# Layer 2's small convolutions on pairs of an even and an odd row

## The chip, the cores and the metric

One Trainium2 chip; the kernel runs on all eight of its cores, each on one image of the batch, with the same program and no exchange between them. The time is the device time of the slowest core in microseconds: 1006.62 us, the median of three runs of the kernel before (1006.21 to 1008.98).

## The reference

Four layers follow each other on an image of 64 channels and 128 x 128 pixels. Each normalises its input, computes on it and adds the result to it. The change lies in layer 2, which computes

```
y  = avgpool(x, 4)                      # 64 x 32 x 32
for i in range(3):                      # block 1, twice the same form:
    h = leaky_relu(conv3x3(y, w1[i]) + b1[i], 0.1)
    y = conv3x3(h, w2[i]) + b2[i] + y
y  = maxpool(y, 2)                      # 64 x 16 x 16
...                                     # block 2: the same three steps at 16 x 16
wt = conv1x1(y, tok_w) + tok_b          # 9 x 64 filters, resized to 128 x 128
out = sum over 3x3 taps of edge_padded(x) * wt
```

All convolutions pad with zeros; everything is float32.

## The kernel before, in words

The program is a row of phases. Each holds one instruction stream per engine, written out by hand with semaphores between them, and ends in a barrier of all engines. Layer 2 is two phases: `layer2_small`, the twelve small convolutions, and `layer2_apply`, the filters and the sum over taps. The averages over 4 x 4 pixels come as sums from layer 1 in the tile `BS`, with the upper half of the image in partitions 0 to 63 (one channel each) and the lower half in 64 to 127.

In `layer2_small` the image keeps these halves. `YP` and `HP` (block 1), `YQ` and `HQ` (block 2) are padded images, 16 or 8 rows in each half. A convolution w (0 to 11; an even one makes the hidden image h, an odd one the sum y) is nine matmuls, one for each tap t, into one PSUM bank: the weights of a tap are a 128 x 128 block with the same 64 x 64 matrix on both halves and zeros elsewhere, and the moving operand is the padded image shifted by the tap, 512 columns in block 1 and 128 in block 2. A float32 matmul shows as two passes in the trace, so a convolution is 18 weight loads and 18 matmuls (line L1468).

After an even convolution ScalarE adds the bias from PSUM (L1456), VectorE applies the leak in SBUF (L1534), and two copies (`fill`, L1495 and L1496) carry the rows next to the seam from one half to the other. After an odd one VectorE adds bias and old y straight from PSUM (L1537) and makes the two copies. Only then may TensorE start the next convolution. Between convolutions 5 and 6 come two maxima for the pooling (L1523, L1525).

Beside this SP's queue loads the weights in twelve transfers (L1443), each with 64-float pieces into the diagonal blocks; VectorE (L1509, L1518) and GpSimd (L1475) clear the zero blocks. GpSimd then clears the tiles of the next phase (L1478, among them `WT`, `g_WT` in the trace) and writes the normalised image into `G` in four pieces (L1484). VectorE copies the table `U` ahead of convolution 9's addition, writes the edges of `G` (`edges`, L1501 to L1507) ahead of convolution 11's, and at the end copies y into `YE` (L1544, L1545), from which the next phase's first matmuls (L1678) read.

`gate` (L38 to L41) is a wait followed by an own instruction that counts a semaphore up.

Of the kernel before, what the change touches and what calls it, by code (L numbers as in the profile page):

```python
# [9 lines left out]
ALU = mybir.AluOpType  # L10
# [3 lines left out]
C = 64  # L14
# [1363 lines left out]
def layer2_small(nc, R, BS, norm, WP, image, k):  # L1378
# [10 lines left out]
    NWP = 6  # L1389
    R1, R2 = S1 // 2, S2 // 2  # L1390
    with phase(nc) as named, ExitStack() as ctx:
# [8 lines left out]
        WTS = WP[:, 0:12 * TAPS * 2, :].rearrange("p n c -> p (n c)").rearrange("p (w t c) -> p w t c", w=12, t=TAPS)  # L1400
        bias = sb("bias", [128, 12])
        YP = sb("YP", [128, R1 + 2, S1 + 2])
        HP = sb("HP", [128, R1 + 2, S1 + 2])
        YQ = sb("YQ", [128, R2 + 2, S2 + 2])
        HQ = sb("HQ", [128, R2 + 2, S2 + 2])
# [3 lines left out]
        cleared = [sem("cleared%d" % h) for h in range(2)]  # L1409
        weights_loaded = [sem("weights_loaded%d" % w) for w in range(NWP)]  # L1410
        padded = sem("padded")
        scale_ready = sem("scale_ready")
        inner_ready = sem("inner_ready")
        halo_ready = sem("halo_ready")
        conv_done = sem("conv_done")
        hid_ev = sem("hid_ev")
        maxed = sem("maxed")
        passed = sem("passed")
# [8 lines left out]


        convs = [(w, (YP, HP)[w % 2], (HP, YP)[w % 2], R1, S1) for w in range(6)]
        convs += [(w, (YQ, HQ)[w % 2], (HQ, YQ)[w % 2], R2, S2) for w in range(6, 12)]  # L1430

        def filled(w):
            return w + 1 + (w >= 6)

        def psum(w, r, n):
            return P[:, w % 2, 0:r * n].rearrange("p (r w) -> p r w", r=r)

        @block.sync
        def _(sp):
            sp.dma_start(bias[:], k["bias2"]).then_inc(const_loaded, 16)  # L1440
            for w in range(NWP):
                for h in range(2):
                    sp.dma_start(WTS[64 * h:64 * h + 64, 2 * w:2 * w + 2, :, 64 * h:64 * h + 64].rearrange("p a t c -> p (a t) c"),  # L1443
                                 k["blocks"][:, 2 * w * TAPS:(2 * w + 2) * TAPS]).then_inc(weights_loaded[w], 16)
# [12 lines left out]

        @block.tensor
        def _(pe):
            for w, s, _, r, n in convs:  # L1460
                if w % 2 == 0:
                    pe.wait_ge(weights_loaded[w // 2], 32)
                    for h in range(2):
                        pe.wait_ge(cleared[h], w // 2 + 1)

                pe.wait_ge(halo_ready, filled(w))
                for t in range(TAPS):
                    mm = nc.tensor.matmul(psum(w, r, n), WTS[:, w, t, :], s[:, t // 3:t // 3 + r, t % 3:t % 3 + n],  # L1468
                                          start=t == 0, stop=t == TAPS - 1)
                mm.then_inc(conv_done, 1)  # L1470

        @block.gpsimd
        def _(pool):
            for w in range(NWP):
                nc.gpsimd.memset(WTS[64:128, 2 * w:2 * w + 2, :, 0:64], 0.0).then_inc(cleared[1], 1)  # L1475
            gate(pool, cleared[1], NWP, passed)
# [11 lines left out]
        def _(dve):  # L1488
            v = nc.vector

            def fill(ins, step, d, r):

                ins.then_inc(inner_ready, 1)
                dve.wait_ge(inner_ready, step)
                v.tensor_copy(d[0:64, r + 1, :], d[64:128, 1, :])  # L1495
                v.tensor_copy(d[64:128, 0, :], d[0:64, r, :]).then_inc(halo_ready, 1)  # L1496

# [10 lines left out]

            v.memset(WTS[0:64, 0:2, :, 64:128], 0.0).then_inc(cleared[0], 1)  # L1509
            for t in (YP, HP, YQ, HQ):  # L1510
                v.memset(t[:, :, :], 0.0).then_inc(padded, 1)
            dve.wait_ge(padded, 4)
            dve.wait_ge(const_loaded, 16)
            v.tensor_scalar(SC16[:, :], norm[:, 0:1], 1.0 / 16, None, ALU.mult).then_inc(scale_ready, 1)
            dve.wait_ge(scale_ready, 1)
            fill(v.tensor_scalar(YP[:, 1:1 + R1, 1:1 + S1], BS[:, :, :], SC16[:, 0:1], norm[:, 1:2], ALU.mult, ALU.add), 1, YP, R1)
            for w in range(1, NWP):
                v.memset(WTS[0:64, 2 * w:2 * w + 2, :, 64:128], 0.0).then_inc(cleared[0], 1)  # L1518
            for w, _, d, r, n in convs:
                if w == 6:  # L1520
                    yi = YP[:, 1:1 + R1, 1:1 + S1]
                    dve.wait_ge(inner_ready, filled(5) + 1)
# [3 lines left out]
                if w == 9:  # L1526
                    dve.wait_ge(tables_loaded, 16 * len(tables))
                    v.tensor_copy(U[:, :, :], U32[:, :, :]).then_inc(u_ready, 1)
# [744 lines left out]
```

## Time and profile before

| | |
|---|---|
| median of the runs | 1006.62 us |
| profiled execution | 1005.82 us |
| its span, slowest core (core 0) | 1004.0 us |
| spans of the eight cores | 998.1 to 1004.0 us |
| mean granted clock of TensorE, core 0 | 0.918 |
| busy, share of the span: TensorE, VectorE, ScalarE, GpSimd | 81%, 67%, 37%, 36% |

All times are microseconds from the start of the span of the core named. A row of a timeline gives the start, the duration (of several instructions together where x says more than one), engine, line, operation, tiles, and in brackets how long the engine was idle before and what ended it. PEld is TensorE's weight load, which overlaps its matmuls. The granted clock (PEclk) is a share of 2.4 GHz: 1.00 is the upper of two levels, 0.50 the lower, 1.2 GHz; values between are means over a stretch.

### The profile page before, as it was taken

What the parts mean: (1) busy time and instruction counts of PE and PEld (TensorE: products, weight loads), DVE (VectorE), ACT (ScalarE), POOL (GpSimd) and SP (SyncE); (2) the same over time, 40 slices, a digit from 0 to 9 for tenths busy, and PEclk for the clock granted to TensorE, in tenths of its full rate; (3) what the DMA queues carried; (4) which work ended last, traced back from release to release, by engine and by line L of the source; (5) the groups of instructions that cost most, each with busy time, mean ns of one, the idle gap of its engine ahead of it and who ended that gap; (6) DMA issues with size and microseconds to landing.
All of it is one profiled execution on the core that took longest, in us unless ns stands there. A gap on an engine that the chain in (4) does not pass through costs nothing. (4 is left out here: it accounts for less than half of the span.)

```text
span 1004.0 us, 12590 instructions; the slowest of 8 cores (998.1 to 1004.0 us)
## 1 busy us (share of the span) xinstructions
PE 814.7 (81%) x4436; PEld 614.9 (61%) x4442; DVE 676.0 (67%) x1069; ACT 374.3 (37%) x586; POOL 358.4 (36%) x256
## 2 busy tenths in 40 slices
PE   0488898999784889999997854787659999599995
PEld 0376798999743668787775632334414443499982
DVE  2788639559246878899988537301589998299616
ACT  2488835761048944432332111000361111288000
POOL 0000000000000027888886554600288886284005
PEclk9999899899976999999998876899999999799788
DMA  9000000000262000000000004800341111300005
GB/s 186 1 1 1 1 1 1 1 1 1 50 150 64 1 1 0 1 1 1 1 1 1 1 1 58 108 1 0 111 158 29 43 42 44 118 1 2 2 1 168
DMA packets 38751, 33.97 MB, mean 34 GB/s; under 512 B 18753, under 2 KB 36385, under 8 KB 37058
## 3 DMA queue, kind: packets, MB, share of 16 engines
q1 hardware_dynamic: 36914, 32.69, 13.6%
q10 hardware_dynamic: 1776, 0.47, 0.3%
q8 instruction: 37, 0.61, 0.2%
q14 instruction: 24, 0.20, 0.1%
HBM read 24.76 MB, written 4.19 MB: 29 GB/s over the span
## 5 line engine op out<-in xcount | busy, mean ns | idle before, releaser
L1150 POOL TENSOR_TENSOR b_ACC<-b_ACC,b_PROD 128x1016 f32<-128x1016 f32 (+3 forms) x69 | 154.4, 2238 | 418.9 <-DVE b_PROD L1284 408.8
L321 ACT ACTIVATE a_D<-a_LINE,a_COORD 128x512 f32<-128x512 f32 x192 | 119.0, 709 | 49.1 <-PE a_P L389 32.0
L1118 PE MATMUL b_P<-b_G,b_W3P 128*128 128x512 f32 (+1 forms) x300 | 97.4, 407 | 13.7 <-DVE b_PROD L1284 7.9
L543 DVE TENSOR_SCALAR a_D<-a_D 128x1024 f32<-128x1024 f32 x96 | 66.6, 694 | 56.1 <-ACT a_D L321 56.1
L389 PEld LDWEIGHTS a_P<-a_D 128*128 128x128 f32 x768 | 90.7, 194 | 18.9 <-DVE a_D L543 15.3
L389 PE MATMUL a_P<-a_D 128*128 128x128 f32 x768 | 95.6, 281 | 6.5 <-DVE a_D L543 5.2
L406 PE MATMUL a_P<-lines,a_XT 128*128 128x128 f32 x768 | 90.5, 283 | 11.3 <-DVE lines L549 11.3
L406 PEld LDWEIGHTS a_P<-lines,a_XT 128*128 128x128 f32 x768 | 90.0, 200 | 12.4 <-issue 12.4
L1764 DVE TENSOR_TENSOR WP<-d_P,g_G 128x512 f32<-128x512 f32 x144 | 90.6, 684 | 4.3 <-DMA lines<-in_x_dram 3.1
L1727 POOL TENSOR_TENSOR WP<-WP 128x512 f32<-128x512 f32 x64 | 80.6, 1271 | 19.9 <-DVE WP L1764 19.1
L1700 PE MATMUL d_P<-WP,ident 128*128 128x512 f32 x160 | 81.8, 595 | 0.6 <-POOL WP L1727 0.5
L1118 PEld LDWEIGHTS b_P<-b_G,b_W3P 128*128 128x128 f32 x300 | 57.9, 196 | 29.5 <-issue 15.7
L1284 DVE SCALAR_TENSOR_TENSOR b_PROD<-b_P,b_b3m,lines 128x1016 f32<-128x1016 f32 (+5 forms) x51 | 61.8, 1214 | 21.0 <-PE b_P L1118 20.8
L1080 PE MATMUL b_P<-b_G,b_WFP 128*128 128x512 f32 x192 | 64.2, 417 | 14.4 <-POOL b_GL L1132 14.4
L1020 PE MATMUL b_P<-b_G,b_W0P 128*128 128x512 f32 (+1 forms) x204 | 65.7, 411 | 5.4 <-ACT b_W0P L906 5.1
L2071 DVE RECIPROCAL f_RT<-f_RT 128x512 f32<-128x512 f32 x16 | 53.5, 3343 | 15.4 <-ACT f_RT L2024 15.4
L549 DVE COPY lines<-a_P 128x512 f32<-128x512 f32 x96 | 63.5, 692 | 0.0
L1253 DVE SCALAR_TENSOR_TENSOR b_P<-lines,b_w,b_P 128x1016 f32<-128x1016 f32 (+5 forms) x51 | 61.8, 1212 | 0.2
L1118 PE MATMUL b_P<-b_GL,b_W3P 128*128 128x512 f32 (+1 forms) x150 | 61.0, 407 | 0.0
L1080 PEld LDWEIGHTS b_P<-b_G,b_WFP 128*128 128x128 f32 x192 | 38.0, 201 | 24.7 <-issue 15.8
L954 ACT ACTIVATE b_W0P<-lines,b_st 64x1024 fp32r<-64x1024 f32 x16 | 18.4, 1150 | 87.5 <-DVE lines L1293 84.0
L1020 PEld LDWEIGHTS b_P<-b_G,b_W0P 128*128 128x128 f32 x204 | 40.3, 201 | 15.1 <-issue 5.5
(318 smaller groups left out, 1389.2 us busy)
## 6 DMA issues: line engine op xcount, KB each, us to landing
WP<-in_w_pairs_dram SPq DMA_DIRECT2D x4, 2080.0 KB, 13.2
a_D<-in_x_dram SPq DMA_DIRECT2D x8, 512.0 KB, 14.2
lines<-in_x_dram SPq DMA_DIRECT2D x8, 512.0 KB, 14.7
lines<-lines SPq DMA_DIRECT2D x128, 32.0 KB, 3.4
out_dram<-lines SPq DMA_DIRECT2D x4, 1024.0 KB, 5.5
WP<-in_blocks_dram SPq DMA_DIRECT2D x12, 288.0 KB, 7.1
a_XT<-in_interp_dram SPq DMA_DIRECT2D x1, 768.0 KB, 8.1
b_ACC<-in_w_dram SPq DMA_DIRECT2D x1, 576.0 KB, 5.9
```

Of the source, the lines that this page charges most:

```text
L321: ins = nc.scalar.activation(D[:, g % UN, m].rearrange("p r w -> p (r w)"), LINE[:, m].rearrange("p r w -> p (r w)"), ACT.Abs, bias=COORD[ ...
L389: mm = nc.tensor.matmul(P[:, ROWS[g % 4], 128 * r:128 * r + 128], D[:, g % UN, 0, r, :], D[:, g % UN, 1, r, :], start=True, stop=True)
L406: mm = nc.tensor.matmul(P[:, 3, 0:128], XT[:, y].rearrange("p v c -> p (v c)"), R[:, y, :], start=y == 0, stop=y == W - 1)
L543: v.tensor_scalar(flat(g), flat(g), 1.0, 1.0, ALU.min, ALU.subtract).then_inc(tents_ready, 1)
L549: v.tensor_copy(out, rows).then_inc(rows_evicted, 1)
L1020: mm = nc.tensor.matmul(P[:, m % 2, 0:n * W], W0P[:, w, x, :], window((G, GL)[g], r0, n, x), start=first, stop=last)
L1080: mm = nc.tensor.matmul(P[:, c % 2, :], WFP[:, w, x, :], window((G, GL)[g], TR * c, TR, x), start=x == i == 0, stop=x == NX - 1 and i == 2)
L1118: mm = nc.tensor.matmul(P[:, 2 + 2 * (s % 2) + u, 0:m * W], W3P[:, w, t, :], (G, GL)[g][:, r0 + TR * u:r0 + TR * u + m, 1:1 + W], start=i ...
L1150: nc.gpsimd.tensor_tensor(acc(p)[:, rr, cc], acc(p)[:, rr, cc], part, ALU.add).then_inc(added, 1)
L1700: mm = nc.tensor.matmul(P[:, 4 + n % 2, :], ident[:, :], PROD[:, (n * TAPS + f) % NS], start=g == 0, stop=g == GROUPS.n - 1)
L1727: nc.gpsimd.tensor_tensor(PROD[:, f % NS], PROD[:, f % NS], PROD[:, s % NS], ALU.add).then_inc(added, 1)
L1764: v.tensor_tensor(PROD[:, s % NS], bank(s % 4), tile(G, n, t // 3, t % 3), ALU.mult).then_inc(prod_ready, 1)
```

## The change

The image is now kept in pairs of rows: partitions 0 to 63 hold the even row of a pair and 64 to 127 the odd one, 16 pairs in block 1 and 8 in block 2. The hidden image is offset by one row, so it has 17 (9) pairs: the odd row of one pair with the even row of the next. With that a 3 x 3 convolution of two output rows reads just two pairs, and takes six blocks (two pairs, three columns) in place of nine; three of the four 64 x 64 parts of each block are filled. They are laid out by the host (`row_pairs`, already used for layer 1, sets the unused parts to zero), so the clears of the weights go and a transfer of 384 KB per convolution brings whole rows.

Each convolution is cut into two runs of pairs of rows, chunk 0 up to `FIRST[w]` and chunk 1 the rest, in separate PSUM banks, each with its own semaphore counts. A run of the next convolution waits only for the evictions that hold its rows (`gate` on `hid_ev` and `sum_ev`); `FIRST` falls from convolution to convolution so that chunk 0 never needs chunk 1's last rows. ScalarE applies bias and leak together from PSUM (Prelu, alpha 0.1), with an own small instruction for the one-half rows at the top and the bottom. The halo copies go. The first y is written by VectorE (low rows) and ScalarE (high rows) together. The pooling takes one maximum along a row and two between the halves. Convolution 11 is evicted straight into `YE`; two one-row copies remain. `edges` moves to just behind the pooling, the copy of `U` behind convolution 7. GpSimd clears HP, YQ and HQ and then does what it did. The biases are SP's second transfer.

```diff
-    NWP = 6
+    NCV = 12
+    NX = 6
     R1, R2 = S1 // 2, S2 // 2
+    FIRST = (10, 9, 9, 8, 8, 7, 6, 5, 5, 4, 4, 3)
...
+        def chunk(w, u):
+            last = tiles(w)[2] + (1 - w % 2)
+            return (0, FIRST[w]) if u == 0 else (FIRST[w], last)
+        def psum(w, u):
+            a, b = chunk(w, u)
+            n = tiles(w)[3]
+            return P[:, 2 * (w % 2) + u, 0:(b - a) * n].rearrange("p (r w) -> p r w", w=n)
...
+            for w in range(NCV):
+                sp.dma_start(WTS[:, w], k["blocks"][:, w]).then_inc(weights_loaded[w], 16)
+                if w == 0:
+                    sp.dma_start(bias[:], k["bias2"]).then_inc(const_loaded, 16)
...
+            act.wait_ge(scale_ready, 1)
+            act.wait_ge(y_cleared, 1)
+            for q in range(2):
+                nc.scalar.activation(YP[64 * q:64 * q + 64, 1 + R1 // 2:1 + R1, 1:1 + S1], BS[64:128, q::2, :], ACT.Identity,
+                                     bias=norm[64:128, 1:2], scale=SC16[64:128, 0:1]).then_inc(high_rows, 1)
             act.wait_ge(const_loaded, 16)
-            for w, _, d, r, n in convs[0::2]:
-                act.wait_ge(conv_done, w + 1)
-                nc.scalar.activation(d[:, 1:1 + r, 1:1 + n], psum(w, r, n), ACT.Identity, bias=bias[:, w:w + 1]).then_inc(hid_ev, 1)
+            act.wait_ge(guards_cleared, 3)
+            for w in range(0, NCV, 2):
+                _, h, r, n = tiles(w)
+                for u in range(2):
+                    a, b = chunk(w, u)
+                    act.wait_ge(conv_done, 2 * w + u + 1)
+                    got = psum(w, u)
+                    if a == 0:
+                        nc.scalar.activation(h[64:128, 0, 1:1 + n], got[64:128, 0], ACT.Prelu, bias=bias[64:128, w:w + 1], alpha=0.1)
+                    if b == r + 1:
+                        nc.scalar.activation(h[0:64, r, 1:1 + n], got[0:64, r - a], ACT.Prelu, bias=bias[0:64, w:w + 1], alpha=0.1)
+                    a0, b0 = max(a, 1), min(b, r)
+                    nc.scalar.activation(h[:, a0:b0, 1:1 + n], got[:, a0 - a:b0 - a], ACT.Prelu, bias=bias[:, w:w + 1], alpha=0.1
+                                         ).then_inc(hid_ev, 1)
...
+            for w in range(NCV):
+                y, h, r, n = tiles(w)
+                src = h if w % 2 else y
+                pe.wait_ge(weights_loaded[w], 16)
+                for u in range(2):
+                    a, b = chunk(w, u)
+                    if w == 0:
+                        gate(pe, low_rows, 2, passed)
+                        gate(pe, high_rows, 2, passed)
+                    elif w == 6:
+                        gate(pe, pooled_ready, 2, passed)
+                    elif w % 2:
+                        gate(pe, hid_ev, w + u, passed)
+                    else:
+                        gate(pe, sum_ev, w - 2 + u + 1, passed)
+                    for x in range(NX):
+                        o, dx = x // 3, x % 3
+                        mm = nc.tensor.matmul(psum(w, u), WTS[:, w, x, :], src[:, a + o:b + o, dx:dx + n],
+                                              start=x == 0, stop=x == NX - 1)
+                    mm.then_inc(conv_done, 1)
...
-            for w in range(NWP):
-                nc.gpsimd.memset(WTS[64:128, 2 * w:2 * w + 2, :, 0:64], 0.0).then_inc(cleared[1], 1)
-            gate(pool, cleared[1], NWP, passed)
+            for t in (HP, YQ, HQ):
+                nc.gpsimd.memset(t[:, :, :], 0.0).then_inc(guards_cleared, 1)
+            gate(pool, guards_cleared, 3, passed)
...
+            def pool_pairs():
+                dve.wait_ge(sum_ev, 6)
+                yi = YP[:, 1:1 + R1, 1:1 + S1]
+                v.tensor_tensor(MX[:, :, :], yi[:, :, 0:S1:2], yi[:, :, 1:S1:2], ALU.max).then_inc(maxed, 1)
+                dve.wait_ge(maxed, 1)
+                dve.wait_ge(guards_cleared, 3)
+                for q in range(2):
+                    v.tensor_tensor(YQ[64 * q:64 * q + 64, 1:1 + R2, 1:1 + S2], MX[0:64, q::2, :], MX[64:128, q::2, :], ALU.max
+                                    ).then_inc(pooled_ready, 1)
+            v.tensor_scalar(SC16[:, :], norm[:, 0:1], 1.0 / 16, None, ALU.mult).then_inc(scale_ready, 1)
+            v.memset(YP[:, :, :], 0.0).then_inc(y_cleared, 1)
+            dve.wait_ge(scale_ready, 1)
+            dve.wait_ge(y_cleared, 1)
+            for q in range(2):
+                v.tensor_scalar(YP[64 * q:64 * q + 64, 1:1 + R1 // 2, 1:1 + S1], BS[0:64, q::2, :], SC16[0:64, 0:1], norm[0:64, 1:2],
+                                ALU.mult, ALU.add).then_inc(low_rows, 1)
...
+            for w in range(1, NCV, 2):
+                y, _, r, n = tiles(w)
+                if w == NCV - 1:
+                    dve.wait_ge(image_cleared, 5)
+                for u in range(2):
+                    a, b = chunk(w, u)
+                    dve.wait_ge(conv_done, 2 * w + u + 1)
+                    if w < NCV - 1:
+                        e = y[:, 1 + a:1 + b, 1:1 + n]
+                        v.scalar_tensor_tensor(e, psum(w, u), bias[:, w:w + 1], e, ALU.add, ALU.add).then_inc(sum_ev, 1)
+                        continue
+                    for q in range(2):
+                        half = slice(64 * q, 64 * q + 64)
+                        ins = v.scalar_tensor_tensor(YE[0:C, 1 + 2 * a + q:1 + 2 * b:2, :], psum(w, u)[half], bias[half, w:w + 1],
+                                                     y[half, 1 + a:1 + b, 1:1 + n], ALU.add, ALU.add)
+                    ins.then_inc(sum_ev, 1)
+                if w == 5:
+                    pool_pairs()
+                    edges()
...
+            dve.wait_ge(sum_ev, NCV)
+            v.tensor_copy(YE[0:C, 0, :], YE[0:C, 1, :])
+            v.tensor_copy(YE[0:C, S2 + 1, :], YE[0:C, S2, :]).then_inc(edges_ready, 1)
...
-    k["blocks"] = np.stack([a[f"L2_conv_{b}_w{j}"][n].transpose(1, 2, 3, 0).reshape(C, TAPS, C) for b, n, j in convs], 1
-                           ).reshape(C, -1, C)
+    k["blocks"] = np.stack([row_pairs(a[f"L2_conv_{b}_w{j}"][n].transpose(1, 2, 3, 0)) for b, n, j in convs], 1)
```

## Rows read from the trace of the kernel before

**Rows 1.** windows of core 0 by stage; columns: length, PE, PEld, DVE, ACT, POOL, PEclk, DMA

```profile
652.00:660.00 8.00, 7.94 (x18) 3.28 (x18) 0.00 (x0) 0.02 (x1) 0.00 (x0) 1.00 0.00 0
...
661.90:671.60 9.70, 9.64 (x18) 3.88 (x18) 0.02 (x1) 0.00 (x0) 0.00 (x0) 0.82 0.00 0
...
694.90:714.00 19.10, 13.56 (x108) 12.51 (x108) 5.30 (x23) 1.11 (x3) 0.00 (x0) 1.00 0.00 1
```

**Rows 2.** timeline of core 0: the start of layer 2, work of all engines

```profile
617.11 0.33 SPq L1440 DMA_DIRECT2D c_bias<-in_bias_dram  x1
...
621.48 1.00 DVE L1495 COPY c_YP<-c_YP 64x34 f32<-64x34 f32 x1
...
623.63 0.96 POOL L1478 MEMSET lines<- 128x1024 f32 x1 [0.15 <-POOL WP L1475]
...
623.98 10.29 PE L1468 MATMUL c_P<-c_YP,WP 128*128 128x512 f32 x18 [10.15 <-DMA WP<-in_blocks_dram]
...
625.32 8.74 POOL L1478 MEMSET g_WT<- 128x10368 bf16 x1
...
634.84 8.57 POOL L1484 TENSOR_SCALAR g_G<-lines,norm 128x2048 f32<-128x2048 f32 x4 [0.29 <-POOL g_YE L1481]
```

**Rows 3.** timeline of core 0: convolution 2 and its hand-over to convolution 3

```profile
651.98 7.97 PE L1468 MATMUL c_P<-c_YP,WP 128*128 128x512 f32 x18 [1.34 <-DVE c_YP L1496]
...
659.98 0.69 ACT L1456 ACTIVATE c_HP<-c_P,c_bias 128x512 f32<-128x512 f32 x1 [24.92 <-PE c_P L1468]
...
661.43 0.18 DVE L1495 COPY c_HP<-c_HP 64x34 f32<-64x34 f32 x1
...
661.85 9.69 PE L1468 MATMUL c_P<-c_HP,WP 128*128 128x512 f32 x18 [1.91 <-DVE c_HP L1496]
```

**Rows 4.** timeline of core 0: pooling, first small convolution, end of the phase

```profile
692.48 0.75 DVE L1537 SCALAR_TENSOR_TENSOR c_YP<-c_P,c_bias,c_YP 128x512 f32<-128x512 f32 x1 [9.78 <-PE c_P L1468]
...
694.13 0.29 DVE L1525 TENSOR_TENSOR c_YQ<-c_MX 128x128 f32<-128x128 f32 x1
...
694.96 2.25 PE L1468 MATMUL c_P<-c_YQ,WP 128*128 128x128 f32 x18 [2.51 <-DVE c_YQ L1496]
...
697.24 0.37 ACT L1456 ACTIVATE c_HQ<-c_P,c_bias 128x128 f32<-128x128 f32 x1 [15.67 <-PE c_P L1468]
...
713.93 0.35 DVE L1537 SCALAR_TENSOR_TENSOR c_YQ<-c_P,c_bias,c_YQ 128x128 f32<-128x128 f32 x1 [1.01 <-PE c_P L1468]
...
716.46 4.20 PE L1678 MATMUL d_P<-g_tok,g_YE 128*32 128x320 f32 x10 [2.57 <-PEq L58]
```

**Rows 5.** DMA issues by line: KB each, us from issue to landing

```profile
b_PROD<-in_w_dram SPq DMA_DIRECT2D x1, 384.0 KB, 4.7
```

**Rows 6.** lines: the gate's instructions, ScalarE's table load and its leak

```profile
L41 PEldq EVENT_SEMAPHORE  x466: 51/51/2502, 54.0 to 990.0; - x156
...
L943 ACT ACTIVATE b_ACC<-b_ACC 128x1024 f32<-128x1024 f32 (+1 forms) x9 | 8.7, 972 | 20.9 <-POOL b_ACC L1150 13.4 <-POOL b_ACC L1157 7.5
...
L896 ACT ACT_TABLE_LOAD x1 | 1.3, 1283 | 2.8 <-PEq L58 2.8
```

**Rows 7.** core 2: timeline of convolution 6, and a window behind it

```profile
684.97 3.77 PE L1468 MATMUL c_P<-c_YQ,WP 128*128 128x128 f32 x18 [2.51 <-DVE c_YQ L1496]
...
689.00:691.00 2.00, 1.09 (x9) 1.09 (x10) 0.63 (x3) 0.14 (x1) 0.00 (x0) 1.00 0.00 0
```

**Rows 8.** line L1959 and windows of core 0 in layer 3, columns as Rows 1

```profile
L1959 PE MATMUL f_P<-csum,f_T x72: 274/320/416, 924.9 to 936.4; 128*128 128x48 f32 x72
...
926.00:928.00 2.00, 2.00 (x20) 2.00 (x19) 2.00 (x2) 0.59 (x1) 1.27 (x1) 1.00 0.00 0
...
930.00:932.00 2.00, 2.00 (x11) 2.00 (x10) 2.00 (x2) 0.00 (x0) 0.00 (x0) 0.50 0.00 0
...
940.00:942.00 2.00, 2.00 (x38) 2.00 (x36) 0.37 (x1) 1.60 (x3) 0.83 (x1) 1.00 0.05 12
```

**Rows 9.** windows of core 0 at the start of the next phase

```profile
718.00:720.00 2.00, 2.00 (x6) 0.64 (x5) 1.26 (x3) 0.77 (x4) 0.09 (x1) 0.50 0.57 163
```

More of the change, by code:

```diff
@@ L1408, in layer2_small @@
         const_loaded = sem("const_loaded")
-        cleared = [sem("cleared%d" % h) for h in range(2)]
-        weights_loaded = [sem("weights_loaded%d" % w) for w in range(NWP)]
-        padded = sem("padded")
+        weights_loaded = [sem("weights_loaded%d" % w) for w in range(NCV)]
+        y_cleared = sem("y_cleared")
+        guards_cleared = sem("guards_cleared")
         scale_ready = sem("scale_ready")
-        inner_ready = sem("inner_ready")
-        halo_ready = sem("halo_ready")
+        low_rows = sem("low_rows")
+        high_rows = sem("high_rows")
         conv_done = sem("conv_done")
         hid_ev = sem("hid_ev")
+        sum_ev = sem("sum_ev")
         maxed = sem("maxed")
+        pooled_ready = sem("pooled_ready")
         passed = sem("passed")
@@ L1426, in layer2_small, with tiles @@
         block = ctx.enter_context(nc.Block())
[L1429 to L1436, printed above, removed]
+        def tiles(w):
+            return (YP, HP, R1, S1) if w < 6 else (YQ, HQ, R2, S2)
+        def chunk(w, u):
[5 more added lines that the diff above has]
+            return P[:, 2 * (w % 2) + u, 0:(b - a) * n].rearrange("p (r w) -> p r w", w=n)
         @block.sync
         def _(sp):
-            sp.dma_start(bias[:], k["bias2"]).then_inc(const_loaded, 16)
-            for w in range(NWP):
-                for h in range(2):
-                    sp.dma_start(WTS[64 * h:64 * h + 64, 2 * w:2 * w + 2, :, 64 * h:64 * h + 64].rearrange("p a t c -> p (a t) c"),
-                                 k["blocks"][:, 2 * w * TAPS:(2 * w + 2) * TAPS]).then_inc(weights_loaded[w], 16)
+            for w in range(NCV):
+                sp.dma_start(WTS[:, w], k["blocks"][:, w]).then_inc(weights_loaded[w], 16)
+                if w == 0:
+                    sp.dma_start(bias[:], k["bias2"]).then_inc(const_loaded, 16)
             sp.wait_ge(image_cleared, 4)
@@ L1458, in _ @@
         @block.tensor
         def _(pe):
[L1460 to L1470, printed above, removed]
+            for w in range(NCV):
[18 more added lines that the diff above has]
+                    mm.then_inc(conv_done, 1)
@@ L1489, in _ @@
             v = nc.vector
[L1491 to L1496, printed above, removed]
             def edges():
@@ L1507, in edges @@
                 v.tensor_copy(G[64:128, 0, :], G[0:64, HR, :]).then_inc(edges_ready, 1)
[L1509 to L1512, printed above, removed]
-            dve.wait_ge(const_loaded, 16)
-            v.tensor_scalar(SC16[:, :], norm[:, 0:1], 1.0 / 16, None, ALU.mult).then_inc(scale_ready, 1)
-            dve.wait_ge(scale_ready, 1)
-            fill(v.tensor_scalar(YP[:, 1:1 + R1, 1:1 + S1], BS[:, :, :], SC16[:, 0:1], norm[:, 1:2], ALU.mult, ALU.add), 1, YP, R1)
@@ L1517, in _ @@
[L1517 to L1522, printed above, removed]
-                    v.tensor_tensor(MX[:, :, :], yi[:, :, 0:S1:2], yi[:, :, 1:S1:2], ALU.max).then_inc(maxed, 1)
-                    dve.wait_ge(maxed, 1)
-                    fill(v.tensor_tensor(YQ[:, 1:1 + R2, 1:1 + S2], MX[:, 0:R1:2, :], MX[:, 1:R1:2, :], ALU.max), filled(6), YQ, R2)
-                if w == 9:
+            def pool_pairs():
[7 more added lines that the diff above has]
+                                    ).then_inc(pooled_ready, 1)
@@ new lines, in _ @@
+            for w in range(1, NCV, 2):
[17 more added lines that the diff above has]
+                    edges()
+                if w == 7:
@@ L1538, in _ @@
-                fill(ins, filled(w) + 1, d, r)
-            dve.wait_ge(inner_ready, filled(11) + 1)
-            dve.wait_ge(image_cleared, 5)
-            for h in range(2):
-                half = YQ[64 * h:64 * h + 64, :, :]
-                v.tensor_copy(YE[0:C, 1 + R2 * h:1 + R2 * h + R2, :], half[:, 1:1 + R2, 1:1 + S2])
-                v.tensor_copy(YE[0:C, (S2 + 1) * h, :], half[:, 1 + (R2 - 1) * h, 1:1 + S2]).then_inc(edges_ready, 1)
+            dve.wait_ge(sum_ev, NCV)
+            v.tensor_copy(YE[0:C, 0, :], YE[0:C, 1, :])
```

18 lines of the change are left out of this document (4 added, 14 removed).

## The prediction

> **What bounds the kernel now.** I read the page's slices first, then the windows by stage [rows 1], then the timeline of the stage that the diff touches [rows 2 to 4]. All five engines meet at a barrier on either side of layer 2's small convolutions, so this phase counts with its whole length: on core 0, the slowest, from the first DMA issue at 617.11 to the first matmul of the next phase at 716.46, 99.35 us [rows 2, 4]. In it TensorE runs twelve convolutions of 18 passes each (nine blocks, two passes for float32), and the reader is to see three things. A convolution at 32 x 32 (block 1) takes 7.97 us at the full 2.4 GHz and 9.7 to 10.3 us where part of it ran at 1.2 GHz [rows 2, 3]. Between two convolutions TensorE stands idle 1.3 to 1.9 us, a chain of ScalarE, VectorE's leak and two halo copies [rows 3]. And block 2, at 16 x 16, is 13.56 us of matmul in 19.1 us: six runs of 2.25 us with a gap after each [rows 1, 4]. VectorE, ScalarE, GpSimd and the DMA queues are off the path once the first weights are there; GpSimd is done at 643.4 [rows 2].
>
> **The start.** TensorE waited until 623.98 for weights [rows 2]. Now convolution 0 needs one transfer of 384 KB; an equal one, issued first among several, landed after 4.7 us [rows 5]. That gives 617.1 + 4.7 + 0.1 = 621.9. If it lands no earlier than the small packets of now, 624.0; an idle queue could give 620.5. Later weights come in time even at 4.7 us apiece, since a convolution of block 1 will take over 5 us. VectorE's and ScalarE's four row scalings and the clears of YP and the guards stand beside this wait. The weight clears on GpSimd and VectorE go away and gain nothing: nothing waited for the later ones.
>
> **Block 1.** An even convolution now has 17 x 32 = 544 columns in each of twelve passes, an odd one 512: 3 x 12 x 1056 = 38,016 columns. A column costs 7.97 / (18 x 512) = 0.865 ns with the drain of the run [rows 3], or 0.83 ns by the difference of the runs with 512 and 128 columns [rows 3, 4]; I take 0.85, so 32.3 us (31.5 to 32.9). Each of the twelve runs of rows has a gate, 0.05 us [rows 6], 0.6 in all. The clock is at half when the work starts, as before, and convolution 0 lost 10.29 - 7.97 = 2.3 us to that [rows 2, 3]; I keep 2.3 (1.7, what convolution 3 lost, to twice that). The evictions vanish from the path: ScalarE costs 0.26 us + 0.83 ns a column and VectorE 0.22 us + 1.04 ns, from the rows with 512 and 128 columns [rows 3, 4]. The longest, a one-row piece and 288 columns on ScalarE, is 0.29 + 0.50 = 0.8 us, beside a run of at least 12 x 224 x 0.85 ns = 2.3 us on the other rows. The leak is inside it, the halo copies are gone. Each gate holds back only TensorE's own queue, whose next run needs just these rows; ScalarE's new wait for the guards is over some 6 us before its first eviction, and the biases, now second in SP's queue, land long before it too. End of block 1: 621.9 + 32.3 + 0.6 + 2.3 = 657.1, where it was 692.5.
>
> GpSimd scales the image (8.57 us [rows 2]) beside VectorE's first evictions. A copy of VectorE beside a GpSimd clear took 1.00 us where 0.18 is usual [rows 2, 3]; whether an eviction that reads PSUM waits so too, no row here shows. Cost 0 to 2 us; I take 0, as 1.5 us of slack covers most of one wait.
>
> ScalarE's function becomes Prelu. L943 ran it nine times behind the square root's table load and no further load stands between [rows 6]: no cost. The Trainium skill ("ScalarE: Activation LUTs", section "Table sets: the hidden batching unit") says that functions come in sets, a switch of set costs a load, and calls should be batched by set; it does not place Prelu. By it two switches, out and back, could be paid, some 2.6 us at this trace's 1.28 us a load; the trace has none.
>
> **The pooling.** From the last eviction's start to the next matmul it was 2.48 us [rows 4]. Two copies of 0.18 go, the last eviction is 288 columns instead of 512 (0.23 less), one more maximum of 0.29 comes: 2.2 us, so block 2 starts at 659.3.
>
> **Block 2, and here I chose.** Its passes rise from 108 to 144 (six convolutions, two runs, six blocks, two passes), and they are short: 48 to 96 columns, on average 816 / 12 = 68. In layer 3 some 20 passes of 48 columns fill 2 us at full clock [rows 8], 0.1 us each, with 0.4 of the columns of a pass of 128 that takes 2.25 / 18 = 0.125 us [rows 4]: here the weight load sets the pace, and I take the price of 128 columns for all, 18.0 us at full clock (from 14.4). At half clock it is 3.77 / 18 = 0.209 us, from core 2, whose clock fell at its pooling [rows 7], 30.1 us (from 26, with 11 passes in 2 us [rows 8]). Which of the two? Three observations. On core 0 the clock fell right after a gap of 1.91 us: convolution 3 has a granted clock of 0.82 over its stretch, and lost 1.7 us [rows 1, 3]. On core 2 it fell after the pooling's 2.51 us, 3.77 us for the 18 passes in place of 2.25, and with these passes of 128 columns it came back: 1.00 at 689 us [rows 7]. And in layer 3 it fell without any gap, in 72 passes of 48 columns back to back: granted 1.00 at 926 us, 0.50 at 930, and it did not come back while they lasted [rows 8]. The new block 2 begins right after a gap of 2.2 us and then has passes of 68 columns on average, nearer to the 48 that held the clock down than to the 128 that brought it back. I take half clock for all of it: 30.1 + 12 x 0.05 = 30.7 us, end at 690.0. Against it stand layer 3's passes of 32 columns on weights 64 wide, which kept 1.00 [rows 8]; the lower end is the full clock, 18.6 us.
>
> Its evictions (0.3 + 0.33 us) fit beside a run of 12 passes at either level. Moved into block 2 are VectorE's edge copies and the copy of U, in stretches where VectorE waits.
>
> **The tail.** From the last eviction to the next phase's first matmul: 2.53 us [rows 4]. Two evictions of half the partitions and two one-row copies replace one eviction, two halo copies and four copies: about 2.2 (2.0 to 2.6), so 692.2. The next phase starts at half clock in both cases, for it drops there now too [rows 9]; it was still full in its first microsecond, so I add 0.4 (0 to 1).
>
> **Sum.** 716.46 - 692.2 - 0.4 = 23.9 us less. The profiled execution took 1005.82 us (span 1004.0); 1006.62 is the median of the runs, 0.8 above it. 1006.62 - 23.9 = 982.7; I say 982.5. Its own range, from the bounds above, is 978 to 987.
>
> **Rivals.**
> - **Block 2 keeps the full clock.** Same sum with 18.6 us: it ends at 677.9, the phase at 680.1, gain 36.4 and 970 us. For it: the 32-column rows, and that the present block 2 is granted 1.00 throughout with gaps in it [rows 1]; against it: the 48-column passes. The Trainium skill ("TensorE: Matmul & The Clock Gate", section "Why this matters for your kernels") would have this one: its advice against drops is to avoid idle gaps between bursts of matmuls, and it allows longer ones than the 2.2 us here. The trace disagrees in a drop after 1.91 us, and in one with no gap.
> - **The clock falls late in block 2, or comes back in it.** Half of the passes at either level: 976 us.
> - **VectorE's second row scaling falls behind GpSimd's clear of WT.** A VectorE operation that meets a GpSimd one can wait for its end (1.00 for 0.18 us), and this clear is 8.74 us long [rows 2]. Then convolution 0 starts about 629 instead of 621.9: 990 us. It decides only if the scaling is issued after the three shorter clears that come first, of which one alone takes 0.96 us [rows 2]; VectorE should be there earlier.
> - **Half clock in both blocks, slower than before.** If the hand-overs between runs leave gaps and the clock never rises, block 1 costs 64.6 instead of 34.6 us: 1012.5 us. It becomes a loss from the point where 23.9 of those 30 us, 80%, are paid. Against it: runs of 512 columns were at 1.00 from 652 to 660 after a gap of 1.34 us [rows 1, 3], and the new passes of block 1 follow each other without one.
>
> **How the numbers follow.** Chances: forecast 0.65, full clock 0.17, part 0.09, the scaling behind the clear 0.05, half clock everywhere 0.02, something unseen 0.02. To leave out no more than 2 in 10 the range runs from the full-clock case with an earlier start, 967, to the forecast's upper end, 987. Three parts in a thousand, 3 us, is about what a measurement of this kernel can tell from no change; all cases but the last two are faster by more: faster 0.96, same 0.015, slower 0.025.
>
> **What would show it.** In the new profile: the first matmul of convolution 0 near 622; block 1 without idle time of TensorE above 0.2 us and about 35 us long, clock 1.00 after the first 5 us; a gap near 2.2 us; then 144 passes in about 31 us with the granted clock near 0.5. A clock of 1.00 there and 19 us make the full-clock rival right. Idle time of TensorE before each run, ended by ScalarE or VectorE, would prove the hidden evictions wrong; an ACT_TABLE_LOAD in this phase the Prelu step; waits of VectorE on GpSimd in the first 30 us the slack.

## The result and the profile after

The changed kernel takes 982.12 us (four runs, 981.59 to 982.51); over the kernel before on the same chip the ratio is 0.9756, 95% interval 0.9741 to 0.9772. The forecast was 982.5. The profiled execution took 982.51 us, its span on the slowest core, now core 5, is 980.7 us. In some executions of the kernels below, single cores or the cores of one die end 10 us or more behind the others at a lower granted clock; the times given are those of the other executions, and where nearly every execution has such a core the phase in the profile is read instead. The spans show at once that the eight cores no longer do the same (columns: span, mean granted clock):

```profile
core 0: 975.8 us, clock 0.909
core 1: 961.7 us, clock 0.924
core 2: 972.2 us, clock 0.910
...
core 5: 980.7 us, clock 0.904
core 6: 962.5 us, clock 0.925
core 7: 963.3 us, clock 0.925
```

Cores 0 and 2 to 5 are 9 to 19 us behind the other three. Timeline of core 5 after, start of the phase and first hand-overs (where [rows 2, 3] show the kernel before):

```profile
618.00 0.33 SPq L1451 DMA_DIRECT2D WP<-in_blocks_dram  x1
...
618.96 1.90 DVE L1552 TENSOR_SCALAR c_YP<-pooled,c_SC,norm 64x256 f32<-64x256 f32 x2
...
621.09 8.74 POOL L1512 MEMSET g_WT<- 128x10368 bf16 x1
...
622.96 7.15 PE L1502 MATMUL c_P<-c_YP,WP 128*128 128x320 f32 x24 [8.26 <-DMA WP<-in_blocks_dram]
...
628.26 0.50 ACT L1480 ACTIVATE c_HP<-c_P,c_bias 128x288 f32<-128x288 f32 x1
...
629.95 5.34 PE L1502 MATMUL c_P<-c_HP,WP 128*128 128x288 f32 x24
...
630.60 8.14 POOL L1518 TENSOR_SCALAR g_G<-lines,norm 128x2048 f32<-128x2048 f32 x4 [0.29 <-POOL g_YE L1515]
...
633.15 0.52 DVE L1564 SCALAR_TENSOR_TENSOR c_YP<-c_P,c_bias,c_YP 128x288 f32<-128x288 f32 x1 [12.29 <-PE c_P L1502]
```

TensorE's rows of block 1 have no bracket after the first: convolution 1 follows convolution 0 without idle time. The pooling and the end of the phase (answering [rows 4]):

```profile
656.70 0.52 DVE L1564 SCALAR_TENSOR_TENSOR c_YP<-c_P,c_bias,c_YP 128x288 f32<-128x288 f32 x1 [2.46 <-PE c_P L1502]
...
658.42 3.94 PE L1502 MATMUL c_P<-c_YQ,WP 128*128 128x96 f32 x24 [1.76 <-issue]
...
682.68 5.33 PE L1502 MATMUL c_P<-c_HQ,WP 128*128 128x48 f32 x24
...
688.05 0.61 DVE L1568 SCALAR_TENSOR_TENSOR g_YE<-c_P,c_bias,c_YQ 64x80 f32<-64x80 f32 x2 [2.00 <-PE c_P L1502]
...
690.29 1.25 PE L1712 MATMUL d_P<-g_tok,g_YE 128*32 128x320 f32 x2 [2.28 <-PEq L58]
```

And windows of core 5 after, as [rows 1] (length, PE, PEld, DVE, ACT, POOL, PEclk, DMA):

```profile
635.00:640.60 5.60, 5.60 (x26) 4.65 (x25) 0.45 (x1) 0.76 (x2) 3.74 (x2) 1.00 0.53 125
656.70:658.40 1.70, 0.00 (x0) 0.01 (x1) 1.57 (x5) 0.00 (x0) 0.00 (x0) 1.00 0.00 0
...
663.00:688.00 25.00, 25.00 (x118) 24.80 (x117) 2.27 (x7) 2.10 (x8) 0.00 (x0) 0.50 0.00 1
690.00:694.00 4.00, 3.71 (x8) 1.25 (x8) 0.81 (x3) 0.69 (x2) 0.20 (x1) 0.50 0.27 82
```

TensorE is never idle in block 1, at a granted clock of 1.00, nor in block 2, at 0.50; the half clock reaches into the next phase. In the gap itself (656.70 to 658.40) the clock is still at 1.00: it falls behind it, in block 2's first passes. What the three quick cores do instead is seen from the line of block 2's matmuls, core 6 above core 5 (nanoseconds: least/median/longest):

```profile
L1502 PE MATMUL c_P<-c_YQ,WP x72: 234/274/321, 655.6 to 669.0; 128*128 128x80 f32 x24, 128*128 128x64 f32 x24, 128*128 128x96 f32 x12, 128*128 128x48 f32 x12
...
L1502 PE MATMUL c_P<-c_YQ,WP x72: 234/421/467, 658.4 to 682.5; 128*128 128x80 f32 x24, 128*128 128x64 f32 x24, 128*128 128x96 f32 x12, 128*128 128x48 f32 x12
```

Core 6 runs block 2 in 16.0 us, core 5 in 29.2 (first to last start). Cores 1, 6 and 7 have a phase of 58.4 us, the others one of 70.8 to 72.3; before it was 96.0 to 99.4 (from the first DMA issue to the next phase's first matmul). The forecast's case and its first rival happen side by side, and the slowest of eight cores shows the forecast's.

### The profile page after: what moved, and what is told of

The parts are those of the page before. It is cut to its first block and busy times, and to the rows that moved or that the text cites. A ratio compares the mean times of both kernels' runs of the same rounds, so it can differ in the third digit from the quotient of the medians.

```text
span 980.7 us, 12746 instructions; the slowest of 8 cores (961.7 to 980.7 us)
## 1 busy us (share of the span) xinstructions
PE 812.0 (83%) x4514; PEld 637.5 (65%) x4514; DVE 658.9 (67%) x1034; ACT 380.5 (39%) x606; POOL 352.9 (36%) x253
## 5 line engine op out<-in xcount | busy, mean ns | idle before, releaser
L321 ACT ACTIVATE a_D<-a_LINE,a_COORD 128x512 f32<-128x512 f32 x192 | 119.4, 711 | 49.3 <-PE a_P L389 32.3
L1118 PEld LDWEIGHTS b_P<-b_G,b_W3P 128*128 128x128 f32 x300 | 57.4, 194 | 29.5 <-issue 15.7
```

What stands on the lines that cost most here:

```text
L321: ins = nc.scalar.activation(D[:, g % UN, m].rearrange("p r w -> p (r w)"), LINE[:, m].rearrange("p r w -> p (r w)"), ACT.Abs, bias=COORD[ ...
L1118: mm = nc.tensor.matmul(P[:, 2 + 2 * (s % 2) + u, 0:m * W], W3P[:, w, t, :], (G, GL)[g][:, r0 + TR * u:r0 + TR * u + m, 1:1 + W], start=i ...
```

## The experiments

Theory after the result: block 1 is as argued; the clock falls where the pooling's gap (the idle time of TensorE between the blocks) is followed by block 2's short passes, and without the gap it would stay up. Rivals: the short passes bring it down alone, the gap brings it down alone, or it is a matter of the chip or the core. "Idle" matmuls below compute nothing that is used; they write to a PSUM bank that the phase leaves free.

**Filling the gap.**

```diff
+                if w == 6:
+                    for _ in range(2):
+                        nc.tensor.matmul(P[:, 4, 0:512], WTS[:, 5, 0, :], HP[:, 0:16, 0:32], start=True, stop=True)
```

> Two extra matmuls of 512 columns (four passes, 1.7 us at full clock) stand in TensorE's queue between convolution 5 and the wait for the pooling, and write a PSUM bank that nobody reads; nothing is computed otherwise. Theory (the gap of 1.76 us is what drops the clock, and block 2 then cannot bring it back): no core falls at the pooling, block 2 takes 17 to 18 us on all eight cores instead of 29.6 on five of them, 967 us (964 to 970). Rival (the short passes of block 2 pull the clock down by themselves): the cores that fall now fall a little later, 975 to 983 us. Rival (extra work on TensorE is paid in full): 984 us.

Measured: 967.36 to 969.44 us, ratio 0.9612 (0.9585 to 0.9639), 16.0 us of block 2 on all eight cores. Core 5, timeline, then a window:

```profile
655.47 1.88 PE L1491 MATMUL c_P<-c_HP,WP 128*128 128x512 f32 x4
657.44 0.32 PE L1505 MATMUL c_P<-c_YQ,WP 128*128 128x96 f32 x1
```

```profile
659.00:673.00 14.00, 14.00 (x128) 14.00 (x127) 2.27 (x7) 3.13 (x12) 0.00 (x0) 1.00 0.00 1
```

The pooling takes as long as it did; only TensorE isn't idle in it. That is worth 13 us. So block 2's short passes, 48 to 96 columns, don't pull the clock down by themselves in 16 us. Passes that are all of 48 columns do: in layer 3, without a gap [rows 8], the clock falls on every core of all 14 profiles, 3.0 to 6.3 us behind the first of the 72 passes.

**Long passes behind the gap.** Block 2 in one run for each convolution, 72 passes of 144 or 128 columns in place of 144 of 48 to 96; the gap stays empty.

```diff
+        def runs(w):
+            return 2 if w < 6 else 1
...
+            if w >= 6:
+                return 0, last
```

> Block 2 in one run of rows per convolution (144 or 128 columns), 72 passes in place of 144, evictions no longer beside TensorE; block 1 unchanged. Theory (block 2 is priced by its passes at the lower clock): on a core whose clock fell 3 x (12 x 0.24 + 12 x 0.21) = 16.3 us of passes and 4 to 5 us of gaps, 21 us instead of 29.6, so 973 us (970 to 976). Rival (longer passes bring the clock back at once): block 2 in 14 us, 965 to 967 us. Rival (overlap matters more than passes): no gain, 981 to 985 us.

Measured: 965.28 to 965.96 us, ratio 0.9588 (0.9569 to 0.9607). My theory's number was wrong and the rival's right: no core fell. Core 7, timeline, then a window:

```profile
657.53 1.71 PE L1510 MATMUL c_P<-c_YQ,WP 128*128 128x144 f32 x12 [1.76 <-issue]
660.17 1.58 PE L1510 MATMUL c_P<-c_HQ,WP 128*128 128x128 f32 x12 [0.93 <-issue]
```

```profile
658.00:668.00 10.00, 6.99 (x54) 6.26 (x53) 2.06 (x7) 1.56 (x6) 0.00 (x0) 1.00 0.00 0
```

The same gap of 1.76 us, and 0.5 to 0.9 us more idle time before each convolution: the clock stays at 1.00. So neither half alone makes the fall here. Passes of 128 columns don't rule it out behind a longer gap: before, two of eight cores fell at the pooling's 2.51 us and got the clock back within block 2 (core 2, [rows 7]), and six kept it, as core 0 did [rows 1]. And the two runs of rows lose in block 2 even at full clock, 16.0 against 13.4 to 13.6 us: they hide 0.9 us of eviction and add twelve passes to each convolution.

**No overlap of the runs.** Each run waits for both evictions.

```diff
-                        gate(pe, hid_ev, w + u, passed)
+                        gate(pe, hid_ev, w + 1, passed)
...
-                        gate(pe, sum_ev, w - 2 + u + 1, passed)
+                        gate(pe, sum_ev, w, passed)
```

> The two runs of a convolution both wait for both evictions of the convolution before; all work is the same, only the overlap is gone. Theory (half of block 1's gain is the hidden eviction): ten hand-overs of 0.7 to 0.9 us, 8 us, and 0 to 3 more from stretches at the lower clock after the new gaps: 988 to 994 us. Rival (the gain is the columns alone, 12 passes of 528 in place of 18 of 512): 982 to 984 us.

Measured: 988.66 to 988.97 us, ratio 0.9817 (0.9801 to 0.9833). Core 3:

```profile
640.74 5.42 PE L1502 MATMUL c_P<-c_HP,WP 128*128 128x256 f32 x24 [0.75 <-issue]
646.79 1.53 PE L1502 MATMUL c_P<-c_YP,WP 128*128 128x256 f32 x6 [0.63 <-issue]
```

The hand-overs come back at 0.6 to 0.75 us, block 1 takes 38.1 to 38.9 us in place of 33.3 to 34.2. With idle time between short passes as well, all eight cores fall in block 2, two of them only 7 us into it, and it takes 29.2 to 33.8 us.

**Work at the start.** Three idle matmuls of 512 columns while the weights are on their way.

```diff
+            for _ in range(3):
+                nc.tensor.matmul(P[:, 5, :], gsum[:, :], BS[:, 0:16, :], start=True, stop=True)
```

> Three extra matmuls of 512 columns on old data (six passes, 5.1 us at the lower clock) run from the start of the phase, while TensorE waits for the first weights; they write a PSUM bank that nobody reads. Theory (convolution 0 starts at the lower clock because TensorE was idle before it): the clock rises earlier, convolution 0 takes 5.5 to 6.5 us instead of 7.15, and 980.5 us (979 to 981.5) results. Rival (the rise comes with time since the first real work, or the fillers delay convolution 0): 982 to 984 us.

Measured: 965.64 and 967.95 us. In the profile block 1 takes 31.8 to 31.9 us on every core; core 5:

```profile
616.31 5.12 PE L1486 MATMUL c_P<-pooled,gsum 128*128 128x512 f32 x6 [3.31 <-PEq L58]
621.26 0.97 PE L1504 MATMUL c_P<-c_YP,WP 128*128 128x320 f32 x3
```

The first convolution finds the full clock, and block 1 takes 2 us less; but the idle matmuls end after the weights have come on most cores, and it starts at +4.9 to 5.1 us, where all cores but one had +3.4 to 4.2. Not foreseen: block 2 is at full clock on all eight cores, with the gap empty and its passes short. So gap and short passes don't suffice either, and something in the history counts. The last experiment takes that up.

**Short passes in the gap.** Eight idle matmuls of 48 columns in place of the two of 512.

> Eight idle matmuls of 48 columns (16 passes, some 1.8 us) stand in TensorE's queue ahead of the pooling's gate, in place of the two of 512 columns: the gap is as short as there, but what fills it is as short as block 2's own passes. Theory (what the clock answers to is short passes and idle time together, so that a gap filled with short passes is no better than an empty one): block 2 still at half on some of the cores, 979 to 983. Rival (idle time alone is what counts, any work fills it): full clock on all cores, 967 to 970.

Measured: 969.3 and 971.79 us. My theory falls: all eight cores at 16.0 us. Core 1, timeline, then a window:

```profile
656.59 1.88 PE L1491 MATMUL c_P<-c_HP,WP 128*128 128x48 f32 x16
658.56 0.66 PE L1505 MATMUL c_P<-c_YQ,WP 128*128 128x96 f32 x4
```

```profile
660.00:673.00 13.00, 13.00 (x120) 13.00 (x118) 1.74 (x5) 3.12 (x12) 0.00 (x0) 1.00 0.01 1
```

It is the idle time that counts in the gap, not what fills it.

**The leak by VectorE.** ScalarE adds the bias (Identity), VectorE applies the leak in SBUF; the gap is filled.

```diff
-                    nc.scalar.activation(h[:, a0:b0, 1:1 + n], got[:, a0 - a:b0 - a], ACT.Prelu, bias=bias[:, w:w + 1], alpha=0.1
-                                         ).then_inc(hid_ev, 1)
+                    nc.scalar.activation(h[:, a0:b0, 1:1 + n], got[:, a0 - a:b0 - a], ACT.Identity, bias=bias[:, w:w + 1]
+                                         ).then_inc(raw_ev, 1)
...
+                    e = h[:, a:b, 1:1 + n]
+                    v.scalar_tensor_tensor(e, e, 0.1, e, ALU.mult, ALU.max).then_inc(hid_ev, 1)
```

> ScalarE only adds the bias (Identity) and VectorE applies the leak in SBUF as an own instruction for each run of rows, which then opens the next convolution's gate; so the leak part of the change is undone. The pooling's gap is filled with two idle matmuls of 512 columns, so that the clock in block 2 doesn't blur the comparison: it is made with the kernel of the filled gap, 969 us. Theory (evictions and the leak are hidden beside the other run of rows in block 1): ScalarE 0.8 us and VectorE's leak 0.5 us make 1.3 to 1.5 us beside a run of 2.6 us, no idle time before a run of block 1, and block 2, where a run is 1.3 us, is just at the edge: 0 to 3 us more, 968 to 973. Rival (leak in PSUM's eviction is worth what it was before, about 0.5 us for each of six even convolutions and two runs, since VectorE is also busy with edges, the table and its wait on GpSimd): 974 to 978, with idle time of TensorE ended by VectorE before odd convolutions.

Measured: 992.9 to 996.4 us, of which some 25 us are one core's loss in layer 3. In the phase itself block 2 is 16.0 us on every core, and block 1 34.0 to 34.3 us on cores 4, 6 and 7, as with the filled gap alone (33.3 to 34.2). The leak is hidden in both forms on these cores. Cores 0 to 3 show 34.6 to 35.6, and 34.8 to 35.4 in the kernel of short passes on the same chip as well. In both profiles TensorE's granted clock on these four cores is 0.81 for 3.7 to 6.3 us of block 1, which is neither of the two levels and no mean of them: it is the same in windows of 0.1 us. Core 0 of the kernel of short passes:

```profile
634.20:640.00 5.80, 5.80 (x23) 4.59 (x22) 0.26 (x1) 0.76 (x2) 3.69 (x2) 0.81 0.45 117
```

On core 5, 35.9 us, this is seen, beside a clock that rose only 6.0 us behind the first matmul (2.9 on core 5 of the change):

```profile
630.21 4.55 POOL L1522 TENSOR_SCALAR g_G<-lines,norm 128x2048 f32<-128x2048 f32 x2 [0.29 <-POOL g_YE L1519]
...
630.62 1.97 DVE L1567 SCALAR_TENSOR_TENSOR c_HP<-c_HP 128x320 f32<-128x320 f32 x1 [10.15 <-ACT c_HP L1481]
...
632.69 2.18 PE L1506 MATMUL c_P<-c_HP,WP 128*128 128x288 f32 x8 [0.83 <-issue]
```

A leak that reads and writes SBUF took 1.97 us beside GpSimd's scaling, where it takes 0.53 elsewhere, and TensorE waited 0.83 us. The kernel before paid more at this place. Its first leak (0.69 us in convolution 2) and a halo copy (0.18) ran beside the same scaling, and TensorE waited 5.40 us for convolution 1, where its later hand-overs are the 1.3 to 1.9 us of [rows 3]; this too went with the change (core 0 before):

```profile
635.09 2.33 DVE L1534 SCALAR_TENSOR_TENSOR c_HP<-c_HP 128x512 f32<-128x512 f32 x1 [5.43 <-ACT c_HP L1456]
637.46 1.92 DVE L1495 COPY c_HP<-c_HP 64x34 f32<-64x34 f32 x1
...
639.66 10.97 PE L1468 MATMUL c_P<-c_HP,WP 128*128 128x512 f32 x18 [5.40 <-DVE c_HP L1496]
```

The change's eviction, with one operand in PSUM, took 0.52 us beside the same instruction (above). The Trainium skill ("GPSIMD Engine Reference", section "Key points") says that the two engines share their way to SBUF, with contention for VectorE instructions of two SBUF inputs; the rows of the two leaks and of the eviction agree.

**Both improvements together, and all three.** Start and one run; then the filled gap as well.

> Three idle matmuls of 512 columns at the start of the phase and block 2 in one run for each convolution. Theory (two gains that add): block 1 loses 2 us less to the low clock than with one run alone (965.9), and block 2 stays at full clock: 963 to 965. Rival (the clock's falls in block 1 move and return, so that the start is worth nothing): 966.

> The same with the pooling's gap filled by two idle matmuls of 512 columns. Theory: the gap costs nothing more where block 2's passes are of 128 and 144 columns, so 963 to 965, within 1 us of the kernel without the filling. Rival (some cores still fall in the gap and only the filling prevents it): 2 to 4 us below the kernel without the filling.

Phases of 54.9 to 55.1 us on cores 4 to 7 and of 55.3 us on cores 6 and 7, against 55.8 to 56.7 for one run alone. The other cores, 56.1 to 56.8 and 56.3 to 59.8 us, were granted 0.81 for 6 to 30 us of the phase. Filling the gap gains nothing that these phases show once the passes are long. The times, from 968.49 us and from 982.7 us up, don't tell the two apart.

**Once more on another chip.**

> The kernel with three idle matmuls of 512 columns at the phase's start and block 2 in one run for each convolution, once more, beside one run alone and the unaltered change on the same chip. In the profiles its block 1 is 31.8 us where the start is undisturbed (33.9 without the idle matmuls), but its first convolution starts 1.3 us later (at +5.0 in place of +3.6 us). Theory (both are true and most of the gain is lost again in the later start): 0.5 to 1 us below one run alone, so 964 to 966. Rival (the two gains add): 963 or less.

> Block 2 in one run for each convolution, alone. Theory: full clock in block 2 on all eight cores again, phase 55.5 to 57 us, 965 to 967. Rival (that no core fell was luck, since the pooling's gap is still there): half of the cores at half clock in the profile, and 973 or more.

> The change as it is, on another chip. Theory (gap and short passes together let the clock fall on about half the cores, each time on others, so the slowest of eight always shows it): 981 to 984, with two to six cores at 28 to 30 us in block 2 and the others at 16. Rival (the fall belongs to the chip or the core of the first profile): all cores at 16 us and 967 to 970, or the same cores 0, 2, 3, 4 and 5.

Ratios to the kernel before: 0.9581 (0.9564 to 0.9598) with start and one run, 962.93 to 965.3 us, and 0.9591 (0.9576 to 0.9606) with one run alone, 963.87 to 966.77 us. The phase gains 1 us by the start (55.0 to 55.3 us, against 55.8 to 56.7 on seven cores and 58.6 on core 0); in the time this can't be told from none. The change itself: 980.54 to 983.09 us, ratio 0.9752 (0.9737 to 0.9767), with 28.5 to 28.8 us of block 2 on cores 1, 2, 4, 5 and 6 and 16.0 on 0, 3 and 7, other cores than on the first chip. It is not the core and not the chip. One run for each convolution in block 2 is the version to keep, some 16 us below the change.

**When the gap comes.** What then decides which cores fall? In windows of 0.1 us I read when the clock rose in convolution 0, and from the line of block 1's matmuls when the last of them started. Windows of core 0, which fell (its rise, then its fall), above those of core 6, which didn't (its rise); then the line, in the same order:

```profile
624.20:624.30 0.10, 0.10 (x1) 0.07 (x1) 0.00 (x0) 0.00 (x0) 0.10 (x1) 0.76 0.84 338
624.30:624.40 0.10, 0.10 (x2) 0.04 (x1) 0.00 (x0) 0.00 (x0) 0.10 (x1) 1.00 1.17 399
658.20:658.30 0.10, 0.10 (x3) 0.10 (x3) 0.00 (x0) 0.10 (x1) 0.00 (x0) 1.00 0.00 0
658.30:658.40 0.10, 0.10 (x3) 0.10 (x3) 0.00 (x0) 0.09 (x1) 0.00 (x0) 0.92 0.00 0
...
623.90:624.00 0.10, 0.10 (x1) 0.10 (x1) 0.00 (x0) 0.00 (x0) 0.10 (x1) 0.70 0.80 307
624.00:624.10 0.10, 0.10 (x2) 0.02 (x1) 0.00 (x0) 0.00 (x0) 0.10 (x1) 1.00 0.95 277
```

```profile
L1502 PE MATMUL c_P<-c_HP,WP x72: 350/378/406, 627.7 to 654.0; 128*128 128x288 f32 x24, 128*128 128x224 f32 x24, 128*128 128x256 f32 x24
...
L1502 PE MATMUL c_P<-c_HP,WP x72: 350/378/406, 627.2 to 653.5; 128*128 128x288 f32 x24, 128*128 128x224 f32 x24, 128*128 128x256 f32 x24
```

654.0 - 624.3 = 29.7 us for core 0, 653.5 - 624.0 = 29.5 for core 6. All 16 cores of the change's two profiles sort by this distance (table below). Core 0's fall, at 658.4, lies 2.2 us behind the end of its gap. On all ten fallen cores it comes 1.5 to 2.3 us behind it, and 34.1 us behind the rise. If the distance decides, a shift of 0.4 us brings all cores to the falling side:

```diff
+                if w == 3:
+                    nc.tensor.matmul(P[:, 4, 0:256], WTS[:, 0, 0, :], WTS[:, 0, 0:2, :], start=True, stop=True)
```

> The change with one idle matmul of 256 columns (two passes, 0.43 us at full clock) ahead of convolution 3: nothing else differs, the pooling's gap only comes 0.4 us later. In the two profiles of the change, the ten cores whose last matmul of block 1 started 29.7 us or more after the clock had risen (up to 30.4) fell at the pooling, and the six at 29.4 or 29.5 us did not. Theory (when the gap comes, counted from the clock's rise, decides which cores fall): all eight cores are now at 29.8 to 30.8 us and all eight fall, block 2 at 28 to 30 us on each, spans 970 to 982, time 981 to 984. Rival (which cores fall is not set by that; the sorting was chance): three or so of the eight stay at full clock, 16 us in block 2 and spans near 962.

Measured: 983.25 to 984.4 us, ratio 0.9771 (0.9747 to 0.9796). All eight cores fell, again 34.1 us behind the rise, block 2 takes 28.8 to 29.3 us on each, and no core is below 974.8 us. This profile alone would not settle it: less the 0.43 us of the idle matmul its cores stand at 29.6 to 30.1 us, so most or all of them might have fallen without it. The spans of all executions do. In the eight of the change, 30 of 64 cores are at 957 to 966 us and 34 at 971 to 982; in the three of the shift, all 24 are at 975 to 983. Core 7, by its number a quick core in the first profile of the change:

```profile
L1504 PE MATMUL c_P<-c_YQ,WP x72: 234/421/467, 655.2 to 679.0; 128*128 128x80 f32 x24, 128*128 128x64 f32 x24, 128*128 128x96 f32 x12, 128*128 128x48 f32 x12
```

| us from the clock's rise to block 1's last start | cores that stayed | cores that fell |
|---|---|---|
| the change, first profile | 29.4 29.5 29.5 | 29.7 29.7 29.8 30.0 30.4 |
| the change, second profile | 29.5 29.5 29.5 | 29.7 29.7 29.7 29.9 30.0 |
| 0.4 us later | none | 30.0 to 30.5, all 8 |
| gap filled, long or short | 29.4 to 30.9, all 16 | none |
| one run in block 2, two profiles | 28.7 to 30.4, all 16 | none |
| work at the start | 32.0 to 32.3, all 8 | none |
| no overlap | none | 34.1 to 34.9, all 8 |

So three things must meet: idle time in the pooling, short passes behind it, and a gap that comes at the wrong moment, counted from the clock's rise. The first two are shown by taking each away, the third by the sorting and the shift together. Why 29.7 us falls and 32 doesn't is open. With work at the start TensorE was still in its gap at 34.1 us (on core 5 the gap lies 32.5 to 34.3 us behind the rise), and the clock stayed up. The last row has idle time between its runs besides; its falls come 37.5 us behind the rise on six cores and 44.4 on two.

## Why the prediction was right, point by point

The profiled execution: 1005.82 - 982.51 = 23.3 us less, forecast 23.9. The terms of the phase were right one by one within about 1.5 us; that the sum hit so closely is partly luck, since their errors cancel against what follows the phase.

- **Start.** Forecast 4.8 us from the first issue, measured 622.96 - 618.00 = 4.96 on core 5, 3.4 to 5.0 on the eight. The row scaling was done 0.23 us ahead of the long clear of `WT` (618.96 + 1.90 against 621.09), so that rival was nearer than its 0.05 suggests.
- **Block 1.** Forecast 35.2, measured 622.96 to 656.66, 33.7 us. Passes and gates were put at 32.9; at full clock they take 32.2 (31.8 to the last start, and that pass). The low clock cost 7.15 - 5.67 = 1.5 us (convolution 0 here and with work at the start) instead of 2.3; on other cores it cost up to 2.4 (block 1 to its last start, 34.2 against 31.8 us), so the term was right and core 5 cheap. Evictions hidden: shown, without overlap it costs 4.6 us. GpSimd's contention 0: right for the eviction from PSUM, and the leak in SBUF would have met it. No table load for Prelu stands in the phase. The later weights took a median of 9.7 us to land, 12 transfers side by side, and nothing waited.
- **Pooling.** From the last eviction's start to the next matmul 1.7 us, forecast 2.2.
- **Block 2.** Half clock as chosen, on the slowest core: 29.6 us, forecast 30.7. The forecast put all 144 passes at half clock; 14 of them still ran at full, before the fall. A pass at half took 0.214 us, not 0.209, and the gates were hidden. At full clock it is 16.0 where the rival said 18.6, a pass 0.111 us and not 0.125, hence 967 to 969 and not 970. As a statement on every core the choice was wrong: 6 of 16 stayed up, and the prediction did not see that the moment of the gap decides. Of its three observations the two with a gap carried the argument. The third, layer 3's fall without a gap [rows 8], is no accident there, but it doesn't carry over: block 2's passes, 68 columns on average and not 48, kept 1.00 wherever the gap was filled. Whether the columns make the difference was not tried. By the rule that the prediction quoted from the Trainium skill ("TensorE: Matmul & The Clock Gate", section "Why this matters for your kernels") no core would have fallen at this gap; ten of sixteen did. Its remedy, no idle time between bursts, is what the filled gap shows to be right.
- **Tail.** 2.24 us, forecast 2.2.
- **The mis-sized term: what follows.** From the next phase's first matmul to the end I added 0.4 us; it is 290.4 on core 5 against 287.5 on core 0 before, 2.9 more. The half clock reaches into the next phase (0.50 from 690 to 694 us), as the prediction said it did before. The ten fallen cores of the two profiles need 289.6 us there on average, the six others 287.9. So some 1.7 us may come with the fall, but the two groups overlap (287.1 to 288.5 and 288.3 to 291.3), and nothing was run to show the cause; the rest lies in the spread of before, 287.5 to 290.9. With core 5 entering the phase 0.9 us later than core 0 did before (618.00 against 617.11), this took back what block 1, the pooling and block 2 gave beyond the forecast, 1.5 + 0.5 + 1.1 us.

## What to carry to other kernels

Cutting work into two runs to hide an eviction pays where a run is long (4.6 us in block 1) and costs where the pass is already as short as its weight load (2.4 us of the phase for block 2, and the clock besides). Where TensorE must wait ahead of a stretch of short matmuls, give it something to do, or keep the passes long: two idle matmuls were worth 13 us here, longer passes 16. And read the clock on every core: the page shows the slowest alone, and three of eight ran another block 2.

## What the runs showed of the hardware

- The granted clock fell 1.4 to 2.3 us behind a gap of 1.76 us, in passes of 48 to 96 columns, and stayed down for the rest of block 2, 27 to 28 us of matmuls without idle time. Passes of 128 and 144 columns with gaps of 0.5 to 1.8 us kept it up on 16 of 16 cores in the two profiles of one run alone. A shift of the gap by 0.4 us turned 34 fallen cores of 64 into 24 of 24, by their spans.
- Short passes differ: 72 of 48 columns brought the clock down without a gap on every core of every profile, 144 of 48 to 96 columns did not. What makes the difference was not tried.
- In four of the five profiles taken on one chip the granted clock was 0.81 in layer 2's phase for 3.7 to 15 us at a stretch: on cores 0 to 3 in all four, on cores 4 and 5 as well in one. What sets it off was not tried.
- A core can also stay low in layer 3, outside this phase. With start and one run, core 5 above core 4 in the same stretch, 85 us, of the profile on the second chip:

```profile
880.00:965.00 85.00, 83.12 (x642) 77.88 (x641) 25.35 (x36) 3.62 (x6) 5.43 (x5) 0.54 0.00 1
...
880.00:965.00 85.00, 68.44 (x693) 58.55 (x691) 41.97 (x53) 7.64 (x14) 17.59 (x13) 0.85 0.18 51
```

The phase took 54.9 and 55.1 us on the two; from its end to the end of the program core 5 needed 314.3 us and core 4 287.5. What sets it off was not tried.
